# Which of two DMA queues loads the first input of an eight-core decoder layer

## The chip, the cores and the metric

The kernel runs on all 8 cores of one Trainium2 chip. Each core computes one of eight sequences by itself, with its own copy of the weights, and no core waits for another. The metric is the device time of the slowest core, in microseconds (us). A measurement is the median of several executions of the compiled program.

## The reference

One decoder layer in fp32, for a sequence of 112 tokens of 1024 numbers (`x`) and a context of 375 rows of 1024:

```
x = x + mamba(layernorm(x))           # w_in: 4096x1024, scan over 16 states, w_out: 1024x2048
x = x + cross_attention(layernorm(x), ctx)
x = x + expert_bias_mix(layernorm(x)) # router: softmax of 64, top 8
```

Only the beginning of the first line matters here. `layernorm(x)` takes mean and variance of each token over all 1024 columns. The first product, `layernorm(x) @ W_in.T`, uses all of `w_in`: 32 tiles of 128 output channels, 16 "x" tiles first and 16 "gate" tiles after them.

## The kernel before, in words

The kernel is written engine by engine. Each engine has its own list of instructions, and they meet at semaphores. The order in which weights are used is one list, `USES`: 16 x tiles, 16 gate tiles, 16 output tiles, 512 KB each. SP (SyncE) issues their loads in this order into 11 slots of the buffer `wr` (`load_tile`, lines 303 to 312). The first 11 tiles need no wait. From then on each load waits on `w_used`, the count of tiles that TensorE has finished with. Tile 0 is loaded as two halves of 256 KB (lines 309 and 310), with a semaphore for each. Right after tile 1, SP issues the load of `cst`, the small constants of 176 KB (line 323).

The input `x` is loaded into the tile `rows` in four column quarters of 112 KB, each with its own semaphore `x_in[p]`. SP issues quarters 0 and 2 (line 319) ahead of its first weights. ScalarE (ACT) issues quarters 1 and 3 (line 439), as its first instructions, ahead of the load of its activation table (line 440).

What follows on the quarters, in order:

- VectorE (DVE) takes the statistics of quarter p when it has landed, in the order 0, 1, 2, 3 (lines 823 to 825, instruction at line 814), and joins them when the fourth is there (line 818).
- ACT computes the reciprocal standard deviation from them (lines 428 and 430). The joined variance needs all 1024 columns, so nothing behind this step can begin before the last quarter.
- DVE normalises four quarters into `xn` (line 829). TensorE (PE) transposes eight blocks of 128 columns (line 595), and ACT copies them to SBUF as `xnT` (line 435).
- PE then projects x tile 0, 1, 2 and so on (line 619), each 16 matmul instructions in the profile, with a wait on the tile's weight semaphore ahead of it. The first half of tile 0's weights is enough for its first half.

Until `xn` is there, PE runs 12 matmuls of the identity matrix with itself (`keep_warm(WARM_UP, YB)`, line 717, 24 instructions in the profile), whose results nobody reads. Behind each projected tile ACT and DVE form the convolution (lines 453 and 843) and ACT its SiLU (line 449). After 16 x tiles come the state inputs and a scan over 32 units (line 902). Output projection, cross-attention and router end the kernel.

```python
for p in range(4):
    dve.wait_ge(x_in[p], 16)
    moments(0, p, quarter(rows, p))
norm_stats(0, 4, 4)
```

Of the kernel before, what the change touches and what calls it, by code (L numbers as in the profile page):

```python
# [106 lines left out]
def decoder_layer(nc, x, ctx, ctx_t, w_in, w_out, w_x, w_dt, consts, means, w_router, b_router, e_bias, out):  # L107
    bc_rows = nc.dram_tensor("bc_rows", (2 * NS, L), F32, kind="Internal").ap()
    kmean_row = nc.dram_tensor("kmean_row", (SK,), F32, kind="Internal").ap()
    with ExitStack() as stack:  # L110
        def sb(name, shape):
            return stack.enter_context(nc.sbuf_tensor(name, shape, F32))
# [4 lines left out]
        def sem(name):  # L117
            return stack.enter_context(nc.semaphore(name))

        rows = sb("rows", [L, H])
# [77 lines left out]
        x_in = [sem(f"x_in{p}") for p in range(4)]  # L199
# [93 lines left out]
        def half(t, k):  # L293
            return t[:, k * HALF:(k + 1) * HALF]

        def quarter(t, k):
            return t[:, k * QUARTER:(k + 1) * QUARTER]
# [3 lines left out]
        @block.sync  # L301
        def _(sp):
            def load_tile(n):
                kind, t = USES[n]
                src = {"x": w_in[t], "gate": w_in[(NI + t) % (2 * NI)], "out": w_out[t % NI]}[kind]
                if n >= SLOTS:
                    sp.wait_ge(w_used, n - SLOTS + 1)
                if n == 0:
                    sp.dma_start(half(wr[:, 0, :], 0), half(src, 0)).then_inc(first_weights, 16)
                    sp.dma_start(half(wr[:, 0, :], 1), half(src, 1)).then_inc(w_in_sem[0], 16)  # L310
                else:
                    sp.dma_start(wr[:, n % SLOTS, :], src).then_inc(w_in_sem[n % SLOTS], 16)

            def load_states(s, first, end):
                part = bc_rows[s * NS + first:s * NS + end, :].rearrange("n t -> (n t)")
                return sp.dma_start(bc_all[:, s, first:end, :].rearrange("p n t -> p (n t)"), part.partition_broadcast(P))

            for p in (0, 2):
                sp.dma_start(quarter(rows, p), quarter(x, p)).then_inc(x_in[p], 16)
            for n in range(len(USES)):  # L320
                load_tile(n)
                if n == 1:
                    sp.dma_start(cst[:, :], consts).then_inc(const_in, 16)
                if n in SSM_LOAD:
                    part = SSM_LOAD.index(n)
                    tiles = slice(*SSM_PARTS[part])
                    sp.dma_start(wx[:, tiles, :], w_x[:, tiles, :]).then_inc(wx_in[part], 16)
                if n == NI:
                    sp.dma_start(mean_w[:, :], means).then_inc(mean_in, 16)
                    sp.dma_start(wdt[0:R, :], w_dt[0:R, :]).then_inc(wdt_in, 16)  # L330
                    sp.wait_ge(zeros_ready, 1)
                    sp.dma_start(wdt[R:R + 1, :], w_dt[R:R + 1, :]).then_inc(wdt_in, 16)
                if n == BC_AT:
                    sp.wait_ge(bc_ready, 1)
                    sp.dma_start(bc_rows, bc[R:SSM, :]).then_inc(bc_stored, 16)
                    sp.wait_ge(bc_stored, 16)
                    load_states(1, CHUNK, NU).then_inc(c1_in, 16)
                    load_states(0, NU, NS).then_inc(b2_in, 16)
                    load_states(1, NU, NS).then_inc(c2_in, 16)
                if n == CONTEXT_AT:  # L340
                    for first, end in KV_ROWS:
                        sp.dma_start(kv[first:end, :, :], ctx.rearrange("(c p) n -> p c n", p=SC)[first:end]).then_inc(kv_in, 16)
                    sp.dma_start(kT[:, :, :], ctx_t).then_inc(kT_in, 16)
                    sp.dma_start(rw[:, :, :], w_router).then_inc(rw_in, 16)
                    sp.dma_start(rb[:, :], b_router[0, :].partition_broadcast(P)).then_inc(rw_in, 16)
                    sp.dma_start(eb[:, :], e_bias).then_inc(eb_in, 16)
            sp.wait_ge(kmean_ready, 3)
            sp.dma_start(kmean_row.rearrange("(p c) -> p c", p=SC), kmean[:, :]).then_inc(kmean_stored, 16)
            sp.wait_ge(kmean_stored, 16)
            sp.dma_start(kmean_all[:, :], kmean_row.partition_broadcast(P)).then_inc(kmean_in, 16)  # L350
            sp.wait_ge(res_ready, 2)
            sp.dma_start(half(out, 0), half(res, 0)).then_inc(stored, 16)
            sp.wait_ge(res_ready, 4)
            sp.dma_start(quarter(out, 3), quarter(res, 3)).then_inc(stored, 16)
            sp.wait_ge(stored, 48)
# [68 lines left out]
        def _(act):  # L424
# [10 lines left out]
                    act.copy(xnT[:, a:b, :], XNT[k][p][:, 0:(b - a) * L]  # L435
                             .rearrange("p (k t) -> p k t", k=b - a)).then_inc(xT_ready, 1)

            for p in (1, 3):
                act.dma_start(quarter(rows, p), quarter(x, p)).then_inc(x_in[p], 16)
            act.preload_act_table_set(LOG_EXP)  # L440
            act.wait_ge(setup, 3)
# [150 lines left out]
        def _(pe):  # L592
# [35 lines left out]
            def ssm_tile(i):  # L628
                for part, (first, _) in enumerate(SSM_PARTS):
                    if i == first:  # L630
                        pe.wait_ge(wx_in[part], 16)
                pe.wait_ge(x_silu, i + 1)
                last = pe.matmul(YB[0:SSM, 0:L], lhsT=wx[:, i, :], rhs=xs[:, i, :], start=(i == 0), stop=(i == NI - 1))
                if i == NI - 1:
                    last.then_inc(ssm_full, 1)
# [436 lines left out]
```

## Time and profile before

| what | value |
|---|---|
| median of 3 runs | 177.47 us |
| lowest and highest of them | 177.38 and 178.16 us |
| the profiled execution, its own time | 177.93 us |
| its span, first to last instruction, slowest core (core 2) | 176.1 us |
| its spans over all cores | 173.9 to 176.1 us |
| PE busy in it | 159.6 us (91% of the span) |
| DVE, ACT, POOL busy | 131.1, 111.1, 100.1 us |
| moved by DMA | 32.80 MB, mean 186 GB/s |

The time of an execution is the span of its slowest core and some 1.8 us around it (177.93 less 176.1). All rows below are of this one execution; times in them count from the first instruction of the core. A row of the timeline gives start, length, engine, line and operation; what stands in square brackets is how long the engine had been idle before it, and what ended that. SPq and ACTq are the queues on which these two engines issue DMAs. The number in front is when an issue began; its landing is told by another view.

### The profile page before, as it was taken

What the parts mean: (1) busy time and instruction counts of PE and PEld (TensorE: products, weight loads), DVE (VectorE), ACT (ScalarE), POOL (GpSimd) and SP (SyncE); (2) the same over time, 40 slices, a digit from 0 to 9 for tenths busy, and PEclk for the clock granted to TensorE, in tenths of its full rate; (3) what the DMA queues carried; (4) which work ended last, traced back from release to release, by engine and by line L of the source; (5) the groups of instructions that cost most, each with busy time, mean ns of one, the idle gap of its engine ahead of it and who ended that gap; (6) DMA issues with size and microseconds to landing.
All of it is one profiled execution on the core that took longest, in us unless ns stands there. A gap on an engine that the chain in (4) does not pass through costs nothing. (4 is left out here: it accounts for less than half of the span.)

```text
span 176.1 us, 3144 instructions; the slowest of 8 cores (173.9 to 176.1 us)
## 1 busy us (share of the span) xinstructions
PE 159.6 (91%) x1096; PEld 132.1 (75%) x1096; DVE 131.1 (74%) x189; ACT 111.1 (63%) x384; POOL 100.1 (57%) x65
## 2 busy tenths in 40 slices
PE   6979999998999989988699896999989899999982
PEld 6969999997999889978689864655727455457871
DVE  5634646543395899999999999999999976615763
ACT  2344233225488999999998999999977730122240
POOL 1000202202066988999799999899999769900000
PEclk9999999999957999999999999999999999999998
DMA  4899999999229999999969997465010000000003
GB/s 122 236 309 332 334 328 305 323 229 362 91 77 179 301 341 308 267 298 287 295 202 333 354 347 251 121 209 154 2 44 0 0 0 0 4 0 0 0 4 104
DMA packets 10263, 32.80 MB, mean 186 GB/s; under 512 B 1536, under 2 KB 2592, under 8 KB 10055
## 3 DMA queue, kind: packets, MB, share of 16 engines
q1 hardware_dynamic: 9864, 32.26, 59.6%
q10 hardware_dynamic: 384, 0.34, 0.6%
q8 instruction: 9, 0.15, 0.4%
q14 instruction: 6, 0.05, 0.2%
HBM read 32.13 MB, written 0.47 MB: 185 GB/s over the span
## 5 line engine op out<-in xcount | busy, mean ns | idle before, releaser
L411 POOL TENSOR_TENSOR h<-h,bc_all 128x896 f32<-128x896 f32 x31 | 64.4, 2095 | 8.0 <-DVE h L902 6.0
L902 DVE TENSOR_TENSOR_SCAN h<-decay,drv 128x896 f32<-128x896 f32 x30 | 60.0, 2011 | 1.9 <-ACT decay L514 1.4
L514 ACT ACTIVATE decay<-decay,a_neg 128x111 f32<-128x111 f32 x220 | 56.9, 352 | 1.1 <-DVE h L902 1.1
L619 PE MATMUL shared<-xnT,wr 128*128 128x112 f32 x256 | 34.0, 288 | 0.0
L619 PEld LDWEIGHTS shared<-xnT,wr 128*128 128x128 f32 x256 | 32.5, 205 | 0.2 <-issue 0.2
L595 PE MATMUL y<-ident,h 128*112 128x128 f32 x240 | 29.8, 273 | 1.0 <-POOL h L411 1.0
L619 PE MATMUL decay<-xnT,wr 128*128 128x112 f32 x256 | 29.4, 276 | 1.2 <-DMA wr<-w_in 1.2
L699 PE MATMUL shared<-wr,v 128*112 128x512 f32 x64 | 30.2, 594 | 0.0
L595 PEld LDWEIGHTS y<-ident,h 128*112 128x112 f32 x240 | 26.6, 134 | 4.8 <-POOL h L411 3.3
L619 PEld LDWEIGHTS decay<-xnT,wr 128*128 128x128 f32 x256 | 29.0, 192 | 1.3 <-DMA wr<-w_in 1.3
L843 DVE SCALAR_TENSOR_TENSOR xs<-decay,cst,xs 128x111 f32<-128x111 f32 (+2 forms) x48 | 15.8, 331 | 14.3 <-ACT xs L453 13.2
L370 POOL TENSOR_TENSOR xd<-xs,cst 128x448 f32<-128x448 f32 x4 | 3.7, 933 | 38.3 <-ACT xs L449 38.3
L891 DVE TENSOR_TENSOR drv<-u,bc_all 128x896 f32<-128x896 f32 x22 | 23.4, 1068 | 0.0
L398 POOL TENSOR_TENSOR drv<-u_pool,bc_all 128x896 f32<-128x896 f32 x9 | 18.9, 2104 | 0.9 <-DVE bc_all L931 0.9
L453 ACT ACTIVATE xs<-decay,cst 128x112 f32<-128x112 f32 x16 | 7.1, 443 | 18.5 <-PE decay L619 18.5
L699 PEld LDWEIGHTS shared<-wr,v 128*112 128x112 f32 x64 | 10.1, 177 | 8.3 <-issue 7.9
L514 ACT ACTIVATE decay<-dt,a_neg 128x111 f32<-128x111 f32 x36 | 11.7, 369 | 0.0
L421 POOL TENSOR_TENSOR kT<-kT,kmean_all 128x375 f32<-128x375 f32 x8 | 8.4, 1088 | 0.0
L717 PE MATMUL y<-ident 128*128 128x128 f32 x34 | 6.8, 384 | 1.6 <-POOL ident L363 1.6
L384 POOL TENSOR_TENSOR u_pool<-dt,xs 128x448 f32<-128x448 f32 (+1 forms) x5 | 4.9, 976 | 5.8 <-DVE dt L867 5.8
L510 ACT COPY decay<-dt 128x112 f32<-128x112 f32 x18 | 5.0, 276 | 4.2 <-DVE h L902 3.0
L717 PEld LDWEIGHTS y<-ident 128*128 128x128 f32 x34 | 6.4, 290 | 1.6 <-POOL ident L363 1.6
(140 smaller groups left out, 156.6 us busy)
## 6 DMA issues: line engine op xcount, KB each, us to landing
wr<-w_in SPq DMA_DIRECT2D x31, 512.0 KB, 14.8
wr<-w_out SPq DMA_DIRECT2D x16, 512.0 KB, 13.4
kT<-ctx_t SPq DMA_DIRECT2D x1, 1500.0 KB, 23.2
kv<-ctx SPq DMA_DIRECT2D x1, 1344.0 KB
bc_all<-bc_rows SPq DMA_DIRECT2D x2, 448.0 KB, 7.5
wx<-w_x SPq DMA_DIRECT2D x2, 384.0 KB, 17.4
wr<-w_in SPq DMA_DIRECT2D x2, 256.0 KB, 6.3
wdt<-w_dt SPq DMA_DIRECT2D x1, 512.0 KB
```

Source lines behind the costliest of these rows:

```text
L398: pool.tensor_tensor(drv[:, q % DRIVES, :, :], by_tile(q, u_pool[:, tile // GT % 2, :, :]), by_state(q, 0), ALU.mult).then_inc(pool_drive, 1)
L411: pool.tensor_tensor(hc, hc, by_state(q, 1), ALU.mult).then_inc(hc_done, 1)
L421: pool.tensor_tensor(keys, keys, kmean_all[:, :].rearrange("q (p c) -> q c p", p=SC), ALU.add).then_inc(kT_centred, 1)
L453: act.activation(xs[:, i, :], XB[i % 4][:, 0:L], ACT.Identity, bias=cb[:, i:i + 1], scale=cw[:, i, KC - 1:KC]).then_inc(conv_started, 1)
L514: ins = act.activation(decay[q % DECAYS][:, r, 1:L], src, ACT.Exp, scale=a_neg[:, tile, n0 + r:n0 + r + 1])
L595: return pe.matmul(o, lhsT=i, rhs=ident[0:k, 0:k], start=start, stop=stop, is_transpose=True)
L619: last = pe.matmul(o, lhsT=w[:, k * P:(k + 1) * P], rhs=xnT[:, k, :], start=(k == 0), stop=(k == NK - 1))
L699: last = pe.matmul(OUT[k][0:L, :], lhsT=v[:, t, :], rhs=w[:, k * HALF:(k + 1) * HALF], start=(t == 0), stop=(t == NI - 1))
L717: pe.matmul(o[:, 0:P], lhsT=ident[:, :], rhs=ident[:, :], start=True, stop=True)
L843: dve.scalar_tensor_tensor(xs[:, i, back:L], XB[i % 4][:, 0:L - back], cw[:, i, KC - 1 - back:KC - back], xs[:, i, back:L], ALU.mult, ALU. ...
L891: dve.tensor_tensor(drv[:, q % DRIVES, :, :], by_tile(q, u), by_state(q, 0), ALU.mult).then_inc(drive_done, 1)
L902: dve.tensor_tensor_scan(o, D[q % DECAYS][:, 0:RUNS * L], drv[:, q % DRIVES, :, :].rearrange("p r t -> p (r t)"), 0.0, ALU.mult, ALU.add). ...
```

## The change

ACT issues all four quarters of `x`, in the order 0, 1, 2, 3. SP issues none, so its first instruction is the load of the first half of weight tile 0. Nothing else differs: sizes, semaphores, slots and the order of the weights are the same.

```diff
@@ -315,8 +315,6 @@
                 part = bc_rows[s * NS + first:s * NS + end, :].rearrange("n t -> (n t)")
                 return sp.dma_start(bc_all[:, s, first:end, :].rearrange("p n t -> p (n t)"), part.partition_broadcast(P))
 
-            for p in (0, 2):
-                sp.dma_start(quarter(rows, p), quarter(x, p)).then_inc(x_in[p], 16)
             for n in range(len(USES)):
                 load_tile(n)
                 if n == 1:
@@ -435,7 +433,7 @@
                     act.copy(xnT[:, a:b, :], XNT[k][p][:, 0:(b - a) * L]
                              .rearrange("p (k t) -> p k t", k=b - a)).then_inc(xT_ready, 1)
 
-            for p in (1, 3):
+            for p in range(4):
                 act.dma_start(quarter(rows, p), quarter(x, p)).then_inc(x_in[p], 16)
             act.preload_act_table_set(LOG_EXP)
             act.wait_ge(setup, 3)
```

## Rows read from the trace of the kernel before

**Rows 1.** All cores: span and mean granted TensorE clock.

```profile
core 0: 174.1 us, clock 0.985
core 1: 175.8 us, clock 0.976
core 2: 176.1 us, clock 0.977
```

**Rows 2.** Core 2, chain that ended last, first piece: start us, us, what.

```profile
134.89 1.45 DVE h L902
```

**Rows 3.** Core 0, the same chain, its first piece.

```profile
132.96 1.46 DVE h L902
```

**Rows 4.** Core 2, timeline, 0 to 14 us: start us, us, engine, line, operation.

```profile
0.74 0.86 SPq L319 DMA_DIRECT2D rows<-x  x2
0.75 0.90 ACTq L439 DMA_DIRECT2D rows<-x  x2
...
1.65 0.42 SPq L309 DMA_DIRECT2D wr<-w_in  x1
1.68 1.28 ACT L440 ACT_TABLE_LOAD   x1 [1.68 <-PEq L1065]
...
4.40 1.11 DVE L814 BATCH_NORM_STATS2 stats<-rows 112x6 f32<-112x256 f32 x3 [0.35 <-DMA rows<-x]
...
5.91 0.29 ACT L428 ACTIVATE stats<-stats,eps 112x1 f32<-112x1 f32 x1 [2.94 <-DVE stats L818]
...
8.16 3.79 PE L619 MATMUL decay<-xnT,wr 128*128 128x112 f32 x32
...
13.11 1.15 PE L619 MATMUL decay<-xnT,wr 128*128 128x112 f32 x8 [1.16 <-DMA wr<-w_in]
```

**Rows 5.** Core 1, timeline of PE, 0 to 14 us.

```profile
8.44 3.74 PE L619 MATMUL decay<-xnT,wr 128*128 128x112 f32 x32
12.75 1.48 PE L619 MATMUL decay<-xnT,wr 128*128 128x112 f32 x11 [0.58 <-DMA wr<-w_in]
```

**Rows 6.** Core 0, timeline of PE, 0 to 14 us.

```profile
1.59 4.63 PE L717 MATMUL y<-ident 128*128 128x128 f32 x24 [1.59 <-POOL ident L363]
...
8.17 6.02 PE L619 MATMUL decay<-xnT,wr 128*128 128x112 f32 x50
```

**Rows 7.** Core 2, tile rows: x's two loads by SP, issue to landing.

```profile
DMA to landing us min/median/max: 2.9/3.1/3.4
```

**Rows 8.** Core 2, tile rows: x's two loads by ACT, issue to landing.

```profile
DMA to landing us min/median/max: 3.6/3.7/3.9
```

**Rows 9.** Core 2, tile wr: first half of weight tile 0, issue to landing.

```profile
DMA to landing us min/median/max: 6.1/6.1/6.1
```

**Rows 10.** Core 2, stretches of 1 us: engines, PEclk, DMA share, GB/s last.

```profile
1.00:2.00 1.00, 0.41 (x2) 0.41 (x3) 0.65 (x1) 0.32 (x1) 0.30 (x2) 1.00 0.14 34
2.00:3.00 1.00, 1.00 (x6) 1.00 (x6) 1.00 (x1) 0.96 (x1) 0.00 (x0) 1.00 0.90 272
3.00:4.00 1.00, 1.00 (x7) 1.00 (x6) 0.61 (x3) 0.00 (x0) 0.00 (x0) 1.00 0.65 185
4.00:5.00 1.00, 1.00 (x7) 1.00 (x7) 0.65 (x3) 0.00 (x0) 0.00 (x0) 1.00 0.56 86
5.00:6.00 1.00, 1.00 (x6) 1.00 (x6) 0.77 (x3) 0.09 (x1) 0.00 (x0) 1.00 0.88 193
6.00:7.00 1.00, 1.00 (x7) 0.84 (x5) 0.53 (x2) 0.41 (x2) 0.00 (x0) 1.00 0.89 234
```

**Rows 11.** Core 2, stretch 50 to 52 us: PE busy first, granted clock (PEclk).

```profile
50.00:52.00 2.00, 2.00 (x12) 2.00 (x11) 1.94 (x4) 1.90 (x7) 1.92 (x1) 0.50 0.38 110
```

**Rows 12.** Core 0, the same view, three stretches.

```profile
50.00:52.00 2.00, 2.00 (x20) 2.00 (x20) 1.68 (x3) 1.93 (x8) 1.00 (x1) 1.00 0.53 196
...
58.00:60.00 2.00, 0.83 (x7) 0.59 (x6) 2.00 (x3) 1.78 (x8) 2.00 (x2) 0.94 1.04 354
60.00:62.00 2.00, 2.00 (x10) 2.00 (x11) 2.00 (x2) 1.72 (x8) 1.81 (x2) 0.50 0.93 338
```

## The prediction

> **What bounds the kernel now.** I read the list of cores first, because the slowest of eight is the metric. Core 2 spans 176.1 us, core 1 175.8, core 0 174.1 [rows 1]. Then the chain of waits that ended last. Its first piece is the scan of line 902 at 134.89 us in core 2 and at 132.96 us in core 0 [rows 2, 3]. From there to the end the two are alike (176.1 - 134.89 = 41.2 and 174.1 - 132.96 = 41.1 us). So core 2 lost its 2 us earlier, and the next question is whether it lost them in the part that this change touches.
>
> The timeline of the first 14 us says that it did, for the larger half. PE begins tile 0 at 8.16 us, projects tiles 0 and 1 in 3.79 us (32 instructions), and would be ready for tile 2 at 11.95. It starts it at 13.11: 1.16 us idle, ended by a weight DMA [rows 4]. Core 1 does the same with 0.58 us idle, from 12.18 [rows 5]. Core 0 runs 50 instructions from 8.17 in 6.02 us, with no such wait [rows 6]. Two orders of events thus meet in PE: x to landing to `xnT`, which sets when tile 0 begins, and the weights, which in some cores set when tile 2 begins.
>
> What sets tile 0? The last statistics of the fourth quarter begin about 5.1 us (three of them from 4.40, 1.11 us in all), ACT's first step of the norm at 5.91, the first projection at 8.16 [rows 4]. These steps run one behind the other, 3.1 us from the last landing to PE. The first half of tile 0, issued at 1.65, lands 6.1 us later, at 7.8 [rows 4, 9]. It is early. So **x sets tile 0 and has no slack; the weights of tile 0 have some; those of tile 2 are 1.2 us late in the slowest core.**
>
> After tile 2, PE goes from tile to tile, and whatever delay it has is handed on: the next stages need all 16 x tiles, and every later weight load waits on PE itself.
>
> **The change, part by part.**
>
> SP's two issues ahead of the weights go: 0.86 us, 0.74 to 1.60 [rows 4]. Each weight issue is then 0.9 us earlier (1.65 to 0.74). For tile 0 that is worth nothing, since x sets its start. For tile 2 it is worth between 0 and 0.9 us: 0 if the bytes ahead of it set its landing, since they are the same bytes in another order; 0.9 if the issue does. The nearest row speaks for little: DMA engines are only 56 to 89% busy at 86 to 234 GB/s in the stretches from 3 to 7 us [rows 10], with loads issued well ahead of them, so it isn't the issue that they lack. It hardly matters, since tile 2 will wait for x instead, below.
>
> ACT issues four where it issued two. Two took 0.90 us [rows 4], 0.45 each, so the four begin at 0.75, 1.20, 1.65 and 2.10. The fourth is at 2.10 where the last began at 1.20: 0.9 us later. Behind them ACT's table load moves from 1.68 to 2.58 and ends at 3.86. Its first user is at 5.91 [rows 4], so this costs nothing. It would cost something only if x were 2 us earlier.
>
> How late does the last quarter land? This is the unknown, and the whole case. **From below:** ACT's loads land 3.6 to 3.9 us behind their issue, SP's two 2.9 to 3.4 [rows 7, 8]. With the same 3.9 it lands at 6.0, that is 0.9 late; with SP's best lag of 2.9 at 5.0, not late at all. **From above:** until now all four quarters were ahead of every weight byte, or beside other quarters. Now they are beside 256 KB halves that are issued at the same moments. Bytes, in thousands: x 459, a first half of tile 0 262, both 524. In core 2 the DMA has moved 34 + 272 = 306 at 3 us, 491 at 4, 577 at 5, 770 at 6, 1004 at 7 [rows 10]. The 459 of x are reached at 3.83. Put one half ahead of the last quarter: 721 bytes are reached at 5.75, 1.9 us later. Put both ahead: 983, at 6.91, 3.1 us later. Were tile 1 ahead too (another 524), at the last stretch's 234 GB/s it would be 5.3 us later.
>
> I take **1.9 us**: both queues issue every 0.45 us and have started together, so the quarters can't stay ahead of all weights, as the value of 0.9 would have it. But a load of 112 KB beside one of 256 KB should not wait for all of it each time. The halves also are what the DMA moved slowest (86 and 193 GB/s in the stretches that held mostly them), and that is a delay that any packet behind them shares.
>
> The sum, by core. Tile 0 starts 1.9 us later, and tile 2 starts 3.8 us after it if its weights are there, which at 13.1 or earlier they are. Core 1: 12.18 + 1.9 = 14.08 against 12.75, so 1.33 later: 175.8 + 1.3 = 177.1. Core 2: 11.95 + 1.9 = 13.85 against 13.11, so 0.74: 176.8. Core 0: the whole 1.9: 176.0. The slowest is now core 1, 177.1 or 1.1 above 176.1. What is late next is nothing: this delay goes to the end. The profiled execution took 177.93; by it the forecast is 179.0. The median of the three is 177.47, and I add the same 1.1 to it: **178.6 us**.
>
> **A rule against the change.** ACT's and SP's loads already run together in the kernel before, and x's 448 KB were through in under 4 us, at 272 GB/s in the best stretch [rows 10]. The Trainium skill, "DMA: Bandwidth & Descriptors", section "Issuing engines are not separate DMA queues", says that loads issued by different engines run on the same 16 DMA engines and interleave, and that issuing from several saves only sequencer time. By this the change takes away a saving of 0.9 us (two engines issuing x) and buys none, which is the sum of rival B below, 177.6.
>
> **The rivals.**
>
> *Only the issue counts (B).* The quarters keep their lag, and the last is 0.9 late. Core 1: 13.08 against 12.75, 0.33 later, 176.2. Core 2: 12.85, or 0.26 earlier if its weights gain as much. The slowest goes from 176.1 to 176.2: **177.6**. For it: ACT's two lags are within 0.3 us though four loads were under way. Against: those four were all x.
>
> *The queues take strict turns (C).* Half a, quarter 0, half b, quarter 1 and so on: both halves are ahead of the last quarter, and it is 3.1 late. Core 1: 15.28 against 12.75, 2.5 later, 178.3: 2.3 above 176.1, or 179.8. On top, the clock can fall. In core 0 PE was busy 0.83 of 2 us at 58 to 60, and the next stretch was granted 0.50, which is 1.2 GHz of 2.4 [rows 12]. At that level 12 matmul instructions fit into 2 us in core 2 where 20 fit at full clock in core 0 [rows 11, 12]. The warm-up matmuls end at 6.2 in core 0 [rows 6], and with tile 0 at 11.3 the pause is 5 us. Half a clock for some 2 us of projection costs about 0.9: **180.7**. The Trainium skill, "DMA: Bandwidth & Descriptors", section "Queues, rings and completion order", says that each DMA engine goes round robin between the queues with work; by that the order would be this one. For it: an alternation is the plain reading of two queues fed at one pace. Against: nothing in the rows shows the order of packets.
>
> *The weights' start wins (D), faster.* The last quarter lands as now, since ACT's lag shrinks to SP's 2.9, and tile 2's weights come 0.9 earlier. The wait at tile 2 goes: core 1 starts it at 12.18, 0.57 earlier, 175.3; core 2 at 12.2, 0.9 earlier, 175.2. The slowest falls by 0.8: **176.7**. It decides from the point where the last quarter is less than about 0.5 us late; above that core 1 gains nothing. Cores 1 and 2 also ran at 0.50 around 50 us [rows 11], unlike core 0, which is the other 0.75 us of the 1.93 that lie between cores 2 and 0 at line 902 (1.93 less 1.18, tile 2 at 13.11 against 11.93). A shift of the early work may move that, either way. Against D: four issues in a row on one queue must be 0.9 later in their issue.
>
> That the change doesn't do what it says can't be here: no wait stands ahead of SP's first weight load, so it goes out at 0.74.
>
> **How the numbers follow.** About 0.5% (0.9 us) is what a measurement of this kernel can tell from no change: the three runs lie within 0.8. "Same" is 176.6 to 178.4.
>
> - Forecast, the last quarter 1.5 to 2.5 late: 0.45. Its own range is 178.0 to 179.4; a sixth of it is "same".
> - B 0.25: nearly all "same".
> - C 0.20: slower.
> - D 0.10: half of it faster, with the clock's help.
>
> Faster 0.05, slower 0.20 + 0.38 + 0.02 = 0.60, same 0.35. The range leaves out the fast half of D, and of C the part beyond 180.7: 176.9 to 180.7.
>
> **What would show it.** In the profile after: `SPq L309` (its new line) at 0.74; the fourth load of x on ACTq at 2.1; the last statistics of x not at 5.1 but at 7.0, B 6.0, C 8.2, D 5.1; the first projection 3.1 us behind that; no weight wait at tile 2 in any core (D: none either, but tile 2 near 12.2). In core 1 the scans then start 1.3 us later than before. I am wrong if x lands less than a microsecond late, if PE waits for weights again though they were issued earlier, or if the delay at tile 2 isn't found again at line 902.

## The result, and the profile after

The changed kernel takes 185.84 us (median of four executions) against 177.43 for the kernel before: the ratio is 1.042, interval 1.037 to 1.046. By the ratio it is 7.4 us slower, by the two medians 8.4, where I had forecast 1.1. In part of the executions, of either kernel, two or more cores are granted a clock of 0.81 from 110 to 119 us on to the end and take 8 us or more longer, so these executions are left out of the ratios (the table further down has none where too few others were left) and these cores out of the spans, and the expectations call the others cores at full clock.

The list of cores of the changed kernel, profiled (185.89 us by itself), its slowest core 6, its fastest 7, and core 1:

```profile
core 1: 180.9 us, clock 0.964
...
core 6: 184.1 us, clock 0.949
core 7: 179.6 us, clock 0.979
```

In the kernel before the eight cores lay between 173.9 and 176.1 us, now between 179.6 and 184.1. The fastest core after is slower than the slowest before, so this isn't a matter of one unlucky core. The chain of waits of core 6 begins with the same scan of line 902 (now 900):

```profile
142.85 1.46 DVE h L900
```

From there to the end it is 41.3 us, as in [rows 2, 3] (41.2 and 41.1). The loss lies before. The timeline of core 6 says where (PE's rows without the warm-up; SPq's are the first issue only):

```profile
0.74 1.85 ACTq L437 DMA_DIRECT2D rows<-x  x4
0.74 0.40 SPq L309 DMA_DIRECT2D wr<-w_in  x1
...
2.62 1.28 ACT L438 ACT_TABLE_LOAD   x1 [2.62 <-issue]
...
4.55 0.43 DVE L812 BATCH_NORM_STATS2 stats<-rows 112x6 f32<-112x256 f32 x1 [1.31 <-DMA rows<-x]
8.38 0.43 DVE L812 BATCH_NORM_STATS2 stats<-rows 112x6 f32<-112x256 f32 x1 [3.40 <-DMA rows<-x]
12.17 0.43 DVE L812 BATCH_NORM_STATS2 stats<-rows 112x6 f32<-112x256 f32 x1 [3.37 <-DMA rows<-x]
13.14 0.43 DVE L812 BATCH_NORM_STATS2 stats<-rows 112x6 f32<-112x256 f32 x1 [0.54 <-DMA rows<-x]
...
13.96 0.29 ACT L426 ACTIVATE stats<-stats,eps 112x1 f32<-112x1 f32 x1 [10.05 <-DVE stats L816]
...
14.99 1.01 PE L593 MATMUL shared<-ident,xn 112*128 112x112 f32 x4 [8.85 <-DVE xn L827]
...
16.54 5.63 PE L617 MATMUL decay<-xnT,wr 128*128 128x112 f32 x40
```

Against [rows 4]: the four issues of x take 1.85 us on ACT's queue, and the first weights go out at 0.74. ACT's table load moves to 2.62 and still costs nothing. So far this is as forecast. But the four statistics of x, which were done at 5.5, now begin at 4.55, 8.38, 12.17 and 13.14, and each of the last three ends an idle time of DVE that a load of x ended. From the last of them to the first projection it is 3.4 us, where it was 3.1. In the eight cores the last quarter lands at 9.9 to 13.1 us (before: 4.7 to 5.6) and the first projection is at 13.3 to 16.5 (before: 8.1 to 8.7), in the middle 6.1 us later. No core waits for weights at tile 2 any more (before, four of the eight did, for 0.6 to 1.2 us).

Why x comes so late is seen by putting the landings of the two queues side by side. First SP's first four loads in core 6, from issue (the start in the row) to landing: half a of tile 0, half b, tile 1, the constants.

```profile
L309 SPq DMA_DIRECT2D wr<-w_in x1: 396/396/396, 0.7 to 0.7; - x1
...
DMA to landing us min/median/max: 3.6/3.6/3.6
...
L310 SPq DMA_DIRECT2D wr<-w_in x1: 421/421/421, 1.2 to 1.2; - x1
...
DMA to landing us min/median/max: 7.0/7.0/7.0
...
L312 SPq DMA_DIRECT2D wr<-w_in x1: 424/424/424, 1.7 to 1.7; - x1
...
DMA to landing us min/median/max: 10.3/10.3/10.3
...
L321 SPq DMA_DIRECT2D cst<-consts x1: 431/431/431, 2.1 to 2.1; - x1
...
DMA to landing us min/median/max: 10.3/10.3/10.3
```

And ACT's four loads of x in the same core, issued at 0.75, 1.20, 1.68 and 2.15:

```profile
DMA to landing us min/median/max: 3.8/3.8/3.8
...
DMA to landing us min/median/max: 7.2/7.2/7.2
...
DMA to landing us min/median/max: 10.5/10.5/10.5
...
DMA to landing us min/median/max: 11.0/11.0/11.0
```

Add the issue times. SP's land at 4.4, 8.2, 12.0 and 12.4 us, x's at 4.5, 8.4, 12.1 and 13.1. The k-th quarter of x comes 0.2 us behind the k-th load of weights, whatever that weighs (256 KB, 256 KB, 512 KB), and the fourth 0.7 behind the constants. It is much the same in every core: the first quarter lands within 0.9 us of half a, the second within 0.3 of half b, the third within 0.3 of tile 1, the fourth within 1.2 of the constants. Each load has 16 increments of its semaphore in the trace, as many as there are DMA engines, and its landing is the last of them. In core 6 those of half b come between 6.37 and 8.16 us and those of the second quarter between 6.56 and 8.35; put in order, they are 0.2 us apart one by one.

The stretches of 1 us in core 6 (the last column is GB/s) show the second part:

```profile
2.00:3.00 1.00, 1.00 (x6) 1.00 (x6) 1.00 (x1) 0.38 (x1) 0.00 (x0) 1.00 0.75 249
3.00:4.00 1.00, 1.00 (x7) 1.00 (x6) 0.24 (x2) 0.91 (x1) 0.00 (x0) 1.00 1.18 219
4.00:5.00 1.00, 1.00 (x7) 1.00 (x7) 0.43 (x1) 0.00 (x0) 0.00 (x0) 1.00 1.07 96
5.00:6.00 1.00, 1.00 (x10) 0.95 (x9) 0.00 (x0) 0.00 (x0) 0.00 (x0) 1.00 0.51 59
6.00:7.00 1.00, 0.14 (x2) 0.00 (x0) 0.00 (x0) 0.00 (x0) 0.00 (x0) 1.00 0.92 143
7.00:8.00 1.00, 0.00 (x0) 0.00 (x0) 0.00 (x0) 0.00 (x0) 0.00 (x0) 1.00 0.90 258
```

At 4 to 7 us the DMA moves 59 to 143 GB/s, where [rows 10] have 86, 193 and 234. In the kernel before, x was through at 5.1 us. Now only its first quarter is; the second waits out this stretch behind half b, and the other two come after it.

### The profile page after: what moved, and what is told of

It is laid out like the page before. It is cut to its first block and busy times, and to the rows that moved or that the text cites. A ratio compares the mean times of both kernels' runs of the same rounds, so it can differ in the third digit from the quotient of the medians.

```text
span 184.1 us, 3144 instructions; the slowest of 8 cores (179.6 to 184.1 us)
## 1 busy us (share of the span) xinstructions
PE 159.7 (87%) x1096; PEld 132.7 (72%) x1096; DVE 131.5 (71%) x189; ACT 111.6 (61%) x384; POOL 100.0 (54%) x65
## 5 line engine op out<-in xcount | busy, mean ns | idle before, releaser
L617 PE MATMUL decay<-xnT,wr 128*128 128x112 f32 x256 | 30.1, 280 | 0.0
L617 PEld LDWEIGHTS decay<-xnT,wr 128*128 128x128 f32 x256 | 29.9, 198 | 0.0
L841 DVE SCALAR_TENSOR_TENSOR xs<-decay,cst,xs 128x111 f32<-128x111 f32 (+2 forms) x48 | 15.9, 331 | 16.3 <-ACT xs L451 15.1
L697 PEld LDWEIGHTS shared<-wr,v 128*112 128x112 f32 x64 | 10.1, 177 | 8.3 <-issue 7.9
L512 ACT ACTIVATE decay<-dt,a_neg 128x111 f32<-128x111 f32 x36 | 11.8, 372 | 0.0
L812 DVE BATCH_NORM_STATS2 stats<-rows 112x6 f32<-112x256 f32 x12 | 4.7, 420 | 8.7 <-DMA rows<-x 8.6
L593 PE MATMUL shared<-ident,xn 112*128 112x112 f32 x4 | 1.0, 408 | 8.9 <-DVE xn L827 8.9
## 6 DMA issues: line engine op xcount, KB each, us to landing
wr<-w_in SPq DMA_DIRECT2D x31, 512.0 KB, 12.2
wr<-w_out SPq DMA_DIRECT2D x16, 512.0 KB, 12.6
kT<-ctx_t SPq DMA_DIRECT2D x1, 1500.0 KB, 22.1
```

The lines of the kernel that those rows point to most:

```text
L512: ins = act.activation(decay[q % DECAYS][:, r, 1:L], src, ACT.Exp, scale=a_neg[:, tile, n0 + r:n0 + r + 1])
L593: return pe.matmul(o, lhsT=i, rhs=ident[0:k, 0:k], start=start, stop=stop, is_transpose=True)
L617: last = pe.matmul(o, lhsT=w[:, k * P:(k + 1) * P], rhs=xnT[:, k, :], start=(k == 0), stop=(k == NK - 1))
L697: last = pe.matmul(OUT[k][0:L, :], lhsT=v[:, t, :], rhs=w[:, k * HALF:(k + 1) * HALF], start=(t == 0), stop=(t == NI - 1))
L841: dve.scalar_tensor_tensor(xs[:, i, back:L], XB[i % 4][:, 0:L - back], cw[:, i, KC - 1 - back:KC - back], xs[:, i, back:L], ALU.mult, ALU. ...
```

## The experiments

This table is the summary; times are in us, of the profiled execution, over its cores. "Landed" is the last byte of x.

| kernel | landed | first projection | spans of the cores | ratio to before |
|---|---|---|---|---|
| before | 4.7 to 5.6 | 8.1 to 8.7 | 173.9 to 176.1 | 1 |
| changed | 9.9 to 13.1 | 13.3 to 16.5 | 179.6 to 184.1 | 1.042 [1.037, 1.046] |
| one_load | 5.7 to 8.6 | 9.8 to 13.0 | 176.4 to 180.3 | |
| two_loads | 7.7 to 9.9 | 11.4 to 13.7 | 178.7 to 180.9 | |
| eight_loads | 15.6 to 18.7 | 19.1 to 22.1 | 186.6 to 189.7 | |
| small_first | 8.4 to 9.2 | 11.8 to 12.6 | 179.1 to 180.2 | |
| warm44 | 10.1 to 12.0 | 13.9 to 15.1 | 179.9 to 181.3 | |
| sp_holds | 4.6 to 7.1 | 8.3 to 10.5 | 175.4 to 178.2 | 1.006 [1.001, 1.012] |
| x_all_on_sp | 4.7 to 6.7 | 8.1 to 10.1 | 174.7 to 179.4 | |
| halves_each | 4.1 to 5.4 | 7.9 to 9.3 | 173.7 to 175.6 | 0.999 [0.993, 1.006] |
| tile0_in_pieces | 9.9 to 11.6 | 13.3 to 15.0 | 180.5 to 182.9 | |
| x_in_pieces | 10.4 to 12.2 | 14.8 to 16.7 | 182.5 to 184.0 | |
| constants_ahead | 7.3 to 8.2 | 10.4 to 11.6 | 177.0 to 179.7 | 1.015 [1.005, 1.024] |
| sp_holds_longer | 4.6 to 5.5 | 8.8 to 10.4 | 178.0 to 179.7 | |

My theory after the result was "turns": each DMA engine takes one load of ACT's queue and one of SP's in turn. The rivals were "shares" (bandwidth is divided by bytes, and the number of loads doesn't matter) and "slow queue" (ACT's queue is slow by itself).

### The number of x's loads: one_load, two_loads, eight_loads

```diff
-            for p in range(4):
-                act.dma_start(quarter(rows, p), quarter(x, p)).then_inc(x_in[p], 16)
+            act.dma_start(rows[:, :], x).then_inc(x_in[0], 16)
```

This is one_load. two_loads uses `half` with `range(2)`, eight_loads blocks of 128 columns with `range(8)`; DVE waits accordingly.

> The changed kernel, but ACT loads x as one transfer of 448 KB. Theory 'turns': each DMA engine takes one load of ACT's queue and one of SP's in turn, whatever their size, so the k-th load of x lands right behind the k-th load of SP. The only load of x then stands behind the first half of weight tile 0 alone: it lands between 4.5 and 7 us, the first projection is at 8 to 10 us, and the time is 177 to 180 us. Theory 'shares': the two queues share the bandwidth by bytes, in which the number of loads doesn't matter: x lands near 11 us as in the changed kernel, and the time stays near 186 us. Theory 'slow queue': ACT's queue is slow by itself: near 186 us too.

> The changed kernel, but ACT loads x in two loads of 224 KB. Turns: the second stands behind the second half of tile 0 (6.8 to 8.2 us in the changed kernel) and lands at 7.2 to 9 us; the first projection is at 10.5 to 12 us; cores at full clock end at 177.5 to 181 us. Shares: x lands near 11 us.

> The changed kernel, but ACT loads x in eight loads of 56 KB. Turns: the eighth lands behind the eighth load of SP, which is x tile 5's weights (they landed at 16.2 to 19.1 us in the changed kernel), so the first projection is at 19 to 22 us and the time is 190 to 194 us. Shares: the same bytes, x lands near 11 us and the time is 186 us, give or take 1. Slow queue: at most the four further issues of 0.45 us, 188 us.

The same 448 KB land the later the more loads they come in: 5.7 to 8.6 us in one, 7.7 to 9.9 in two, 9.9 to 13.1 in four, 15.6 to 18.7 in eight. (two_loads landed and began its projection up to 0.9 and 1.7 us later than I had written; its spans are as expected.) The timeline of core 2 of eight_loads:

```profile
0.75 4.94 ACTq L437 DMA_DIRECT2D rows<-x  x8
...
7.12 0.43 DVE L812 BATCH_NORM_STATS2 stats<-rows 112x6 f32<-112x256 f32 x1 [3.88 <-DMA rows<-x]
11.08 0.43 DVE L812 BATCH_NORM_STATS2 stats<-rows 112x6 f32<-112x256 f32 x1 [3.54 <-DMA rows<-x]
14.50 0.43 DVE L812 BATCH_NORM_STATS2 stats<-rows 112x6 f32<-112x256 f32 x1 [2.99 <-DMA rows<-x]
18.63 0.43 DVE L812 BATCH_NORM_STATS2 stats<-rows 112x6 f32<-112x256 f32 x1 [3.70 <-DMA rows<-x]
...
22.03 2.34 PE L617 MATMUL decay<-xnT,wr 128*128 128x112 f32 x10
```

Each of DVE's statistics waits for two loads of x, and they come 3.4 to 4.1 us apart. The eighth lands at 18.6 and its partner, tile 5's weights, at 19.2; in all eight cores it lands 0.2 to 1.1 us ahead of the partner, and not behind it as I had written. And core 2 of one_load, where all four statistics run together:

```profile
0.74 0.42 ACTq L436 DMA_DIRECT2D rows<-x  x1
...
7.72 1.41 DVE L811 BATCH_NORM_STATS2 stats<-rows 112x6 f32<-112x256 f32 x4 [4.47 <-DMA rows<-x]
...
12.00 12.24 PE L616 MATMUL decay<-xnT,wr 128*128 128x112 f32 x97
```

The one load is there at 7.7, 0.3 us behind half a (7.4). "Shares" and "slow queue" both fall with this: the same queue and the same bytes, four different arrivals with the changed kernel's. One rival is left by these runs. The fewer the loads, the longer each row of x is (4 KB in one load, 512 bytes in eight), so a turn of a single row would give the same order; that is tested further down. one_load missed in size: I had expected a landing at 4.5 to 7 us and a time of 177 to 180, it took 181.6 to 182.3 with the last cores at 8.6. Half a itself lands at 5.4 to 8.1 there, where it landed at 3.8 to 6.7 in the changed kernel: beside rows of 4 KB it is slower too.

### The size of the partner: small_first

```diff
-                    sp.dma_start(half(wr[:, 0, :], 0), half(src, 0)).then_inc(first_weights, 16)
-                    sp.dma_start(half(wr[:, 0, :], 1), half(src, 1)).then_inc(w_in_sem[0], 16)
+                    for part in range(4):
+                        done = first_weights if part < 3 else w_in_sem[0]
+                        sp.dma_start(quarter(wr[:, 0, :], part), quarter(src, part)).then_inc(done, 16)
```

PE waits for three of the four before its first projection.

> The changed kernel, but SP loads weight tile 0 in four loads of 128 KB where it were two of 256 KB; x stays in four loads on ACT. Turns: the fourth quarter of x stands behind 512 KB of weights and no longer behind tile 1 and the constants, which is where the second half of tile 0 landed in the changed kernel (6.8 to 8.2 us): the first projection is at 10 to 11.5 us, the time 180 to 183 us. Shares: unchanged, 186 us. Slow queue: unchanged, 186 us.

x lands at 8.4 to 9.2, within 0.2 us of the fourth quarter of tile 0 (8.4 to 9.2), 2 us before the changed kernel in the middle. The first projection is at 11.8 to 12.6, up to 1.1 us later than I had written, since the fourth load lands later than half b had. The spans (179.1 to 180.2) are as expected.

### The queue alone: sp_holds, x_all_on_sp

```diff
+            sp.wait_ge(x_in[0], 16)
```

This wait stands ahead of the first weights in sp_holds. x_all_on_sp is the kernel before with `range(4)` on SP and nothing on ACT.

> The changed kernel, but SP waits until the first quarter of x has landed before it issues any weights. All of x is issued before any weight then, by one queue alone, which leaves the price of four issues on one queue by itself. Turns: no weight load is there to take a turn, the last quarter lands at 5.3 to 6.0 us, the first projection is at 8.5 to 9.3 us; the weights are issued 2 us later than before, so PE waits at tile 2 until about 14.5 us; cores at full clock end at 175 to 178.5 us. Slow queue: x lands near 11 us again and the cores end at 180 to 184 us.

> The kernel before, but SP issues all four quarters of x ahead of its weights and ACT none. Turns: x is ahead of all weights in one queue and has no other beside it: the last quarter lands at 5.3 to 6.0 us (issued at 2.1 us), the first weights are issued at 2.55 us instead of 1.65, cores at full clock end 0 to 1.5 us later than before (174 to 177 us). If one queue by itself moves x too slowly, whichever engine owns it, x lands after 8 us and the cores end beyond 178 us.

With no weights beside it, ACT's queue brings x at 4.6 to 5.4 us in six of eight cores (6.2 and 7.1 in the others, which agrees with neither theory). The four issues on one queue, which I had priced at 0.9 us, cost 0.3 at most in those six (5.4 against 5.1 in the middle of the cores before). The weights go out at 3.0 us instead of 0.74 (3.65 in one core), and the kernel is still some 6 us faster than the changed one (1.006 of the kernel before, against 1.042; slowest cores 178.2 against 184.1). x_all_on_sp, the other queue alone, brings x at 4.7 to 5.4 us, with again one core late (6.7). Five of its cores end at 174.7 to 176.1, three at 177.5, 178.1 and 179.4, beyond the range that I gave. The slowest of them had x at 5.2 and began its projection at 8.3, so it lost its time later.

### The price of the low clock: warm44

```diff
-WARM_UP = 12
+WARM_UP = 44
```

> The changed kernel with 44 warm-up matmuls for 12, so that PE is busy until about 14 us. x lands as in the changed kernel (9.9 to 13.1 us). If the low clock between 8 and 20 us costs what cores 0 and 7 of the changed kernel say (1.5 us of the distance between them), the time falls by 1.5 to 3 us, to 183 to 184.5 us. If the late x is all of the loss, it stays at 186 us.

In core 6 of the changed kernel PE is idle from the end of the warm-up (6.1 us) to 15.0. Two stretches of it (PE first, with its instructions; the granted clock is the sixth share):

```profile
8.00:10.00 2.00, 0.00 (x0) 0.00 (x0) 0.43 (x1) 0.00 (x0) 0.00 (x0) 0.60 0.70 247
...
16.00:18.00 2.00, 2.00 (x11) 2.00 (x11) 0.45 (x2) 1.36 (x5) 0.00 (x0) 0.50 0.98 303
```

PE does 11 instructions in 2 us at 0.50 (1.2 GHz), where it does 19 to 21 at full clock. The clock fell to 0.50 like this in all eight cores, behind pauses of 4.7 to 8.9 us. In core 2 of warm44 it stays:

```profile
8.00:10.00 2.00, 2.00 (x21) 2.00 (x20) 0.43 (x1) 0.00 (x0) 0.00 (x0) 1.00 0.95 297
...
14.00:16.00 2.00, 2.00 (x19) 1.81 (x18) 0.72 (x4) 1.50 (x5) 0.00 (x0) 1.00 0.80 289
```

From its list of cores:

```profile
core 2: 181.3 us, clock 0.977
core 3: 180.4 us, clock 0.983
```

From the first projection to the end, its four cores in the table take 165.3 to 166.7 us (mean 165.9: 181.3 less 14.6 in core 2, and so on), those of the changed kernel 166.1 to 167.8 (mean 167.3). So the low clock behind the late x costs 1.4 us. The slowest core falls from 184.1 to 181.3, but 1.9 of these 2.8 us is an earlier first projection (14.6 against 16.5), as x itself came earlier there; so 1.4 is the better measure, just under the 1.5 to 3 that I had expected. Nor are the extra matmuls free: in core 3 x was there at 10.1 us and PE was still warming up until 14.2, so that its first projection came 4.9 us behind x instead of 3.4.

### What a turn is: tile0_in_pieces, x_in_pieces

In all runs so far a load of x was 7 packets for each of the 16 DMA engines, and one of weights 8. These two change the number and not the bytes.

```diff
+                    to = wr[:, 0, :].rearrange("p (k two c) -> p two k c", two=2, c=P)
+                    of = src.rearrange("p (k two c) -> p two k c", two=2, c=P)
+                    sp.dma_start(to[:, 0], of[:, 0]).then_inc(first_weights, 16)
+                    sp.dma_start(to[:, 1], of[:, 1]).then_inc(w_in_sem[0], 16)
```

x_in_pieces does the same to `rows` and `x`, on ACT's queue.

> Is a turn one load, or one packet? In all runs so far a load of x was 7 packets on each DMA engine (112 rows over 16 engines) and a load of weights 8, so that the two can't be told apart. This is the changed kernel with tile 0 loaded by two loads of the same 256 KB, but of every second block of 128 columns each: 4 packets of 512 bytes a row, 32 for each engine instead of 8. PE waits for both before it begins. Turn of a load: nothing changes for x, its last quarter lands behind the constants at 9.9 to 13.1 us. Turn of a packet: the 28 packets of x pass beside the 32 of the first load of weights, and the last quarter lands before or with it, at 4 to 7.5 us; the first projection then waits for tile 0 alone, at 8 to 11 us.

> The other side of the same question: ACT loads x in two loads of 224 KB, each of every second block of 128 columns, which makes 28 packets of 512 bytes of each on an engine, 56 in all. Turn of a load: as two_loads, x lands behind the second half of tile 0 at 7.7 to 10 us and cores at full clock end at 178.5 to 181 us. Turn of a packet: as eight_loads, which had the same 56 packets: x lands at 15.6 to 18.7 us, cores end at 186 to 190 us.

Core 2 of tile0_in_pieces:

```profile
3.27 15.40 SPq L314 DMA_DIRECT2D wr<-w_in  x10
...
8.31 0.43 DVE L815 BATCH_NORM_STATS2 stats<-rows 112x6 f32<-112x256 f32 x1 [4.61 <-DMA rows<-x]
9.60 0.43 DVE L815 BATCH_NORM_STATS2 stats<-rows 112x6 f32<-112x256 f32 x1 [0.87 <-DMA rows<-x]
11.59 0.43 DVE L815 BATCH_NORM_STATS2 stats<-rows 112x6 f32<-112x256 f32 x1 [1.56 <-DMA rows<-x]
...
14.99 9.23 PE L620 MATMUL decay<-xnT,wr 128*128 128x112 f32 x69
```

The last quarter still lands at 9.9 to 11.6: a turn is not one packet. The first is through at once (3.0 to 3.7): SP takes 0.68 us for its first issue instead of 0.40, and x has the first turn. Each later quarter then lands by the load one place further ahead: the second 0.2 to 1.6 us before half a, the third within 0.4 us of half b, the fourth within 0.4 of tile 1, in all eight cores. I had written that nothing would change for x; the place changed, and the time hardly did. In x_in_pieces neither value comes: x is complete at 10.4 to 12.2, later than two loads (7.7 to 9.9) and earlier than eight with the same 56 packets (15.6 to 18.7). Its first load lands at 7.0 to 7.9, by half b (7.2 to 7.6), and its second up to 1.7 behind the constants (10.6 to 11.1). A load of 28 packets seems to take two turns and one of 32 (tile0_in_pieces) just one. So the rule is "a load, if it is not large in packets", and where it breaks is open.

### The smallest loads as partners: constants_ahead

```diff
+            for p in range(4):
+                part = slice(p * NCONST // 4, (p + 1) * NCONST // 4)
+                sp.dma_start(cst[:, part], consts[:, part]).then_inc(const_in, 16)
```

> The changed kernel, but SP issues the constants (176 KB, until now behind tile 1) first, in four loads of 44 KB, and then the weights. ACT still loads all of x. Each turn of x then stands behind a small load: the last quarter lands at 5 to 6.5 us, the first projection is at 8.2 to 9.6 us, and the weights are issued at 2.55 us. If turns are the loss, this ends near the kernel before: cores at full clock at 174.5 to 178 us. If four issues of x on ACT's queue or the traffic of weights as such are the loss, it stays at 180 us and more.

This is the changed kernel with 44 KB loads in the places of 256 and 512 KB, and it takes back two thirds: 1.015 for 1.042 (by the interval, between 0.4 and 0.9 of the loss). The landing (7.3 to 8.2) is later than I expected (5 to 6.5), and so are the first projection (10.4 to 11.6 against 8.2 to 9.6) and the cores (177.0 to 179.7 against 174.5 to 178). One part of it is that the small loads don't hurry the DMA: between 4 and 5 us it moves 40 to 105 GB/s in the eight cores, between 5 and 6 us 107 to 309, and the last three quarters go through this. The order is still that of turns, but with partners smaller than a quarter of x the two no longer land together: the second quarter comes up to 2.1 us behind its partner.

### A better version? halves_each

```diff
-            for p in (0, 2):
-                sp.dma_start(quarter(rows, p), quarter(x, p)).then_inc(x_in[p], 16)
+            sp.dma_start(half(rows, 0), half(x, 0)).then_inc(x_in[0], 16)
...
+            act.dma_start(half(rows, 1), half(x, 1)).then_inc(x_in[1], 16)
```

> The kernel before, but x in two loads of 224 KB: SP loads the left half, then the weights; ACT loads the right half. Turns: ACT's only load has SP's load of x as its partner, or at worst the first half of tile 0: it lands at 4.6 to 5.6 us; the weights are issued 0.45 us earlier. The time is that of before, less 0 to 0.8 us. Shares: the second half of x shares with weights from 1.2 us on and lands near 6 us: 0.5 to 1 us slower.

0.999, interval 0.993 to 1.006: no difference. x on two queues, each load beside another of x, is what the kernel before did, and fewer loads add nothing to it. No version here beats the kernel before.

### The slow stretch: sp_holds_longer

The wait of sp_holds is on `rs_ready` here, and SP's first weights go out at 6.1 to 7.0 us.

> In every kernel so far the DMA moves least between 4 and 7 us (14 to 200 GB/s in most cores), whatever was issued before. This is sp_holds, but SP waits until ACT has the reciprocal deviation of x, at about 6.5 us, so that no weight moves before 7.5 us. If the slow stretch belongs to that time of the launch, the first two tiles now come at 300 GB/s and more from their first microsecond: both halves of tile 0 land within 3.5 us of their issue. If it belongs to the first use of the weights, it moves with them: under 200 GB/s in the first two microseconds of their transfer, and the halves land 5 us and more behind their issue, as in sp_holds. Cores at full clock end 2 to 5 us later than before.

The quarters, alone in the DMA, in core 2:

```profile
0.75 1.82 ACTq L438 DMA_DIRECT2D rows<-x  x4
...
3.27 0.76 DVE L813 BATCH_NORM_STATS2 stats<-rows 112x6 f32<-112x256 f32 x2
4.43 0.75 DVE L813 BATCH_NORM_STATS2 stats<-rows 112x6 f32<-112x256 f32 x2 [0.40 <-DMA rows<-x]
```

x is complete at 4.6 to 5.5 us. This is the cleanest measure of four issues on one queue: no later than before. The halves of tile 0 land 2.5 to 3.5 and 3.0 to 4.3 us behind their issue, where the first took 4.3 to 6.0 in sp_holds (issued at 3.0), so the slow stretch doesn't simply go with the first weights. But between 8 and 11 us the DMA moves only 141 to 303 GB/s in every stretch of 1 us but one, where in the other kernels the middle of these stretches is 295 to 349. So part of the slowness seems to have moved with the weights, and neither theory is shown. Also, with weights 5.4 to 6.3 us later than in the changed kernel, the cores end at 178.0 to 179.7 (the middle at 178.8, where it is 181.8 there).

## Why the prediction was wrong, point by point

- **What bounds the start.** Right: x sets tile 0 in all cores and had no slack. The delay of tile 0 is found again at the end: in the mean of the cores it is 6.2 us at the first projection and 7.1 at the end (in the middle of them 6.1 and 7.4). From the first projection on they take 167.3 us against 166.5 before, so 0.8 is added there: less than the 1.4 of the clock. The waits at tile 2 that are gone (0.6 to 1.2 us in four cores) are the nearest row for the rest; no run takes the two apart.
- **SP's 0.9 us.** Right that they are worth nothing. SP issues 0.9 earlier, and tile 1, which landed at 9.0 to 10.0, now lands at 8.8 to 12.0.
- **ACT's four issues, 0.9 us.** Wrong, and small: sp_holds_longer has x at 4.6 to 5.5, where two queues brought it at 4.7 to 5.6.
- **The last quarter 1.9 us late. This is the step that failed.** I wrote that "a load of 112 KB beside one of 256 KB should not wait for all of it each time". It does wait for all of it, each time, and for tile 1 and the constants too: 5.9 us late in the middle of the cores (10.9 against 5.1). I had worked out the order with tile 1 ahead, 5.3 us late, and left it outside the range; the strict order of rival C, if followed for four quarters, has four loads ahead of the last and not the two that I put there. Rival C was right in kind and cut short.
- **The sizes within it.** Bytes over the core's total rate was the wrong measure as well: in core 6 the 1687 thousand bytes up to the constants are moved at 10.5 us, and the last quarter lands at 13.1. The 16 DMA engines don't finish a load together: the increments of the last quarter's semaphore come between 8.84 and 13.11 us there, and it lands with the last. The rows that I had could have told me. By bytes x was reached at 3.83 us in the kernel before, where its last quarter landed at 5.1; and that x was "through in under 4 us" was a misreading, as it took from 0.74 to 5.1. (And a slip of 0.1 us: rival B's core 1 comes to 176.1, not 176.2.)
- **The clock.** I gave it to rival C alone, at 0.9 us. It fell to 0.50 in all eight cores and cost 1.4.
- **The wait at tile 2** went in all cores, as predicted; nothing came of it, as x was later still.

## What to carry to other kernels

If a transfer is urgent, what counts is how many loads of the other queue stand before its last piece, and how large those are, more than its own bytes or the engine that issues it. Put it ahead in its own queue and keep large loads out of the other one until it is through; or make it few loads. Splitting an urgent input into pieces, to start early on the first, makes its last piece later when the other queue holds large loads.

## What was not expected of the hardware

Two queues fed together take turns by loads of very unequal size: 112 KB and 512 KB each count as one, and the second and third quarter land within 0.3 us of their partners in all eight cores. And from about 4 to 6 us the DMA is slow in most cores of most kernels, whether the first weights were issued at 0.74, 1.65 or 3.0 us: the middle of the cores in one stretch of 1 us is 62 to 246 GB/s, against 295 to 349 from 8 to 11 us. It isn't so in every core. In two_loads four cores moved 285 to 338 GB/s from 4 to 6 us and had x at 7.7 to 8.7 us; the other four moved 39 to 143 and had it at 9.7 to 9.9. With the first weights issued behind that stretch, their first half landed within 2.5 to 3.5 us of its issue. The cause of the slow stretch stays open, and so does how much of the 5.9 us it adds to the turns.
